# Re-placing routing pieces, row scatters, biases and output copies in a two-layer kernel

**Profile.** One profiled execution on the slowest core, in us unless ns is written; L12 is line 12 of the kernel. 1 busy time (PEld: TensorE's weight loads), 2 busy tenths in 40 slices (PEclk: granted clock), 3 DMA queues, 4 the chain that ended last, 5 costly groups with the idle time before them and its releaser, 6 DMA issues.

```text
span 783.1 us, 13894 instructions
## 1 busy us (share of the span) xinstructions
PE 719.0 (92%) x5093; PEld 571.3 (73%) x5093; DVE 558.5 (71%) x1173; ACT 380.0 (49%) x732; POOL 345.6 (44%) x337
## 2 busy tenths in 40 slices
PE   3789998999999899999899999888999979999996
PEld 2578874598877278887448876636899968888885
DVE  6776995466697748589756789747775679786755
ACT  4345127634424835512664441285476655364563
POOL 5454134452323525413444338743042678644433
PEclk9999999999999999999999999999999999999998
DMA  6812000100100100200010042210476641100000
GB/s 198 294 69 79 1 1 4 60 1 9 68 1 4 59 2 1 76 1 1 3 59 1 1 162 88 75 43 1 143 246 236 191 123 28 54 1 28 1 28 28
DMA packets 32195, 48.35 MB, mean 62 GB/s; under 512 B 3648, under 2 KB 26752, under 8 KB 31872
## 3 DMA queue, kind: packets, MB, share of 16 engines
q1 hardware_dynamic: 28048, 38.18, 14.8%
q0 software_dynamic: 3072, 8.39, 3.4%
q10 hardware_dynamic: 1008, 0.88, 0.4%
HBM read 27.32 MB, written 19.92 MB: 60 GB/s over the span
## 4 chain that ended last, share of the span: by engine, by line
PE 59%; DVE 19%; POOL 7%; issue 6%; ACT 5%; DMA 2%; SPq 1%; DVEq 0%; POOLq 0%; ACTq 0%
PE PS L552 36%; PE PS L1970 3%; PE PS L1935 3%; PE PS L2101 3%; POOL x_sort L963 2%; PE PS L1956 2%; PE PS L2078 2%; ACT union L1470 2%; POOL hid_l L648 2%; POOL union L1114 2%; PE PS L1920 2%; PE PS L1933 2%; DVE acc L657 1%; DVE hid_t L643 1%; DVE mx L1737 1%
## 5 line engine op out<-in xcount | busy, mean ns | idle before, releaser
L648 POOL TENSOR_TENSOR hid_l<-hid_t,hid_h 128x512 fp32r<-128x512 f32 x64 | 89.0, 1391 | 185.0 <-ACT hid_h L638 184.8
L552 PE MATMUL PS<-xTh,Wh 128*128 128x512 f32 x256 | 110.6, 432 | 3.0 <-ACT hid_t L632 1.7
L1737 DVE TENSOR_REDUCE mx<-PS 128x1 f32<-128x384 f32 (+3 forms) x176 | 102.6, 635 | 14.2 <-PE PS L1935 13.7
L638 ACT ACTIVATE hid_h<-hid_t 128x512 fp32r<-128x512 f32 x64 | 40.3, 630 | 135.5 <-DVE hid_t L643 135.5
L552 PE MATMUL PS<-xTh,Wl 128*128 128x512 f32 x256 | 101.9, 398 | 0.0
L552 PE MATMUL PS<-xTl,Wh 128*128 128x512 f32 x256 | 101.3, 396 | 0.0
L552 PE MATMUL PS<-Wh,hid_h 128*128 128x256 f32 x256 | 78.7, 308 | 5.8 <-POOL hid_l L648 5.8
L632 ACT ACTIVATE hid_t<-PS 128x512 f32<-128x512 f32 x64 | 37.9, 593 | 87.9 <-PE PS L552 87.8
L1470 ACT ACTIVATE union<-PS 128x512 f32<-128x512 f32 (+1 forms) x144 | 68.1, 567 | 16.1 <-PE PS L1956 15.8
L643 DVE TENSOR_TENSOR hid_t<-hid_t,PS 128x512 f32<-128x512 f32 x64 | 43.9, 685 | 43.2 <-PE PS L552 43.0
L552 PE MATMUL PS<-Wl,hid_h 128*128 128x256 f32 x256 | 73.2, 286 | 0.0
(11 more groups left out here) (318 smaller groups left out, 1923.2 us busy)
## 6 DMA issues: line engine op xcount, KB each, us to landing
wraw<-w_ffn_dram SPq DMA_DIRECT2D x8, 768.0 KB, 4.8
wraw<-x_sort SPq DMA_DIRECT2D x24, 256.0 KB, 3.2
y_sort<-oTs SPq DMA_DIRECT2D x24, 256.0 KB
x_sort<-oTs SPq DMA_DIRECT2D x1, 4096.0 KB, 15.7
unit_raw<-w_moe_dram SPq DMA_DIRECT2D x1, 3072.0 KB, 11.5
acc<-x_dram SPq DMA_DIRECT2D x4, 512.0 KB, 7.5
x_sort<-oTs SPq DMA_DIRECT2D x1, 2048.0 KB, 21.5
out_dram<-yout SPq DMA_DIRECT2D x4, 512.0 KB, 2.9
```

Source lines behind the costliest of these rows:

```text
L552: ins = eng.matmul(psum, lhs, rhs, start=first and n == 0, stop=last and n == 3 * len(pairs) - 1)
L638: eng.activation(hid_h[n % 2][m][:, :], hid_t[h % 2][:, :], ACT.Copy).then_inc(XS["hi_done"], 1)
L648: eng.tensor_tensor(hid_l[n % 2][m][:, :], hid_t[h % 2][:, :], hid_h[n % 2][m][:, :].bitcast(F32), ALU.subtract).then_inc(XS["lo_done"], 1)
L1737: emptied(dve.tensor_reduce(mx[:, t, h:h + len(heads)], bank[:, 0:len(heads) * w].rearrange("p (j q) -> p j q", q=w), AX.X, ALU.max), RING ...
```

**Old kernel.**

| | before |
|---|---|
| median of 3 runs | 786.17 us |
| lowest to highest | 784.23 to 787.71 us |
| profiled execution, its own time | 784.81 us |
| its span | 783.1 us |
| TensorE (PE) busy | 719.0 us, 92% |
| VectorE (DVE) busy | 558.5 us, 71% |
| ScalarE (ACT) busy | 380.0 us, 49% |
| GpSimd (POOL) busy | 345.6 us, 44% |
| granted TensorE clock, mean | 0.986 |

**Task.**

```python
x = L0_attn_x                                   # (4, 512, 256)
xn = _layernorm(x)
x = x + _L0_attn_ref(xn, ...) + _L0_ffn_ref(xn, ...)
xn = _layernorm(x)
x = x + _L1_attn_ref(xn, ...) + _L1_ffn_ref(xn, ...)

# _L0_attn_ref: causal attention, 16 heads of 16, then
top_scores, top_idx = jax.lax.top_k(softmax(hm @ gate_w), 2)
moe_out = sum(expert_outs[tok, top_idx] * top_scores / sum(top_scores))
# _L0_ffn_ref, for 7 routed experts and a shared one
output += silu(x @ W1[e]) * (x @ Wg[e]) @ W2[e] * w_e
# _L1_attn_ref
vk = einsum('bhen,bhdn->bhed', v_pad, relu(k)); out = (vk @ relu(q)) / last_row
# _L1_ffn_ref
h = relu(x @ w1)**2; y = (h * rsqrt(mean(h**2) + eps)) @ w2
```

**Patch.** Lists and tables of places change, and six functions with them. In the second pass the pieces of the choice ("sel") come at pieces 8, 11 and 13 instead of 15, 17 and 19 (the output copies of VectorE stand at 18, 29 and 40), and ternary, unit and weight pieces move around them. Of 24 row scatters of the last body 20 stay in the first pass, at a wider spacing, and 4 go behind the second pass. One expert step of the last body goes from the first pass to the place between the maxima and the second pass. In the front the first gate activation goes ahead of the exponential, and two products go into `dve_route`. Two of four combines of batch 1 go around the normalisation of batch 0, the reciprocal root of which has 12 gathers ahead of it instead of 14. In layer 2 the biases of batch 0 are added earlier, the sums of squares stand ahead of the last product, and the output is stored in two halves.

```diff
--- before.py
+++ after.py
@@ -99,15 +99,15 @@
 
 
 
-LAYER2 = ([("wt", 1)] + [("cmb", t) for t in range(NT)] + [("stats", 0), ("wt", 2), ("wt", 3)]
+LAYER2 = ([("wt", 1)] + [("cmb", t) for t in range(2, NT)] + [("stats", 0), ("wt", 2), ("wt", 3)]
           + [("kv", 0), ("kv", 1), ("kv", 2), ("h", 0), ("kv", 3), ("cmn", 0), ("cmn", 1), ("hi", 0), ("h", 1)]
           + [("lo", 0), ("q", 0), ("norm", 0)]
-          + [("hi", 1), ("h", 2), ("lo", 1), ("y", 0), ("q", 1), ("hi", 2), ("cmn", 2), ("wt", 4), ("vk", 0), ("h", 3), ("lo", 2)]
+          + [("hi", 1), ("bias", 0), ("bias", 1), ("h", 2), ("lo", 1), ("y", 0), ("q", 1), ("hi", 2), ("bias", 2), ("bias", 3), ("cmn", 2), ("wt", 4), ("vk", 0), ("h", 3), ("lo", 2)]
           + [("y", 1), ("tx", 0), ("hi", 3), ("o1", 0), ("o1", 1), ("h", 4), ("tl", 0), ("lo", 3), ("y", 2)]
-          + [("o1", 2), ("o1", 3), ("bias", 0), ("hi", 4), ("bias", 1), ("h", 5), ("lo", 4), ("tx", 1), ("y", 3)]
-          + [("ot", 0), ("ot", 1), ("hi", 5), ("bias", 2), ("h", 6), ("tl", 1), ("lo", 5), ("y", 4)]
-          + [("bias", 3), ("hi", 6), ("h", 7), ("lo", 6), ("pr", 0), ("y", 5), ("hi", 7), ("pr", 1), ("lo", 7)]
-          + [("y", 6), ("pr", 2), ("pr", 3), ("y", 7), ("sum", 0), ("fin", 0)])
+          + [("o1", 2), ("o1", 3), ("hi", 4), ("h", 5), ("lo", 4), ("tx", 1), ("y", 3)]
+          + [("ot", 0), ("ot", 1), ("hi", 5), ("h", 6), ("tl", 1), ("lo", 5), ("y", 4)]
+          + [("hi", 6), ("h", 7), ("lo", 6), ("pr", 0), ("y", 5), ("hi", 7), ("pr", 1), ("lo", 7)]
+          + [("y", 6), ("pr", 2), ("pr", 3), ("sum", 0), ("y", 7), ("fin", 0)])
 RING2 = Ring(5, [(s, "act" if s[0] in ("kv", "q") else "dve") for s in LAYER2
                  if s[0] in ("kv", "q", "vk", "h", "o1", "ot", "pr")])
 KEEP = 3
@@ -121,13 +121,14 @@
 PLACES = dict(w2=32, start=1, qkv=1, rope=4, split0=6, split1=4, qt=(2, 5, 7), p1=(1, 3, 6, 9),
               skip=(), inside=1, negm=3, nt=3, av=1, ot=1, ao=1, wo=1)
 POS_AT = {1: 0, 3: 1, 5: 2}
-PLACES_LAST = dict(PLACES, skip=(20,), inside=-1, negm=2, nt=2, ao=2, wo=3)
-SENT_AT = {4 + (i * 17) // 10: i for i in range(TOP * NT * EARLY)}
+PLACES_LAST = dict(PLACES, skip=(20, 31), inside=-1, negm=2, nt=3, ao=2, wo=3)
+SENT_FIRST = 20
+SENT_AT = {4 + (i * 20) // 10: i for i in range(SENT_FIRST)}
 FIRST_AT = {8: "c1", 18: "c2", 22: "c3"}
-TERN_AT = {3: ("tern", 0), 6: ("tern", 1), 9: ("tern", 2), 21: ("tern", 3), 27: ("tern", 4), 30: ("tern", 5)}
-SEL_AT = {15: ("sel", 0), 17: ("sel", 1), 19: ("sel", 2)}
-UNIT_AT = {3: ("us", 0), 13: ("us", 3), 25: ("us", 4), 33: ("us", 5), 42: ("us", 6)}
-WEIGH_AT = {23: ("wt", 0), 25: ("wt", 1), 32: ("wt", 2), 37: ("wt", 3), 39: ("wt", 4)}
+TERN_AT = {3: ("tern", 0), 6: ("tern", 1), 19: ("tern", 2), 21: ("tern", 3), 31: ("tern", 4), 33: ("tern", 5)}
+SEL_AT = {8: ("sel", 0), 11: ("sel", 1), 13: ("sel", 2)}
+UNIT_AT = {3: ("us", 0), 13: ("us", 3), 22: ("us", 4), 33: ("us", 5), 36: ("us", 6)}
+WEIGH_AT = {23: ("wt", 0), 25: ("wt", 1), 35: ("wt", 2), 41: ("wt", 3), 42: ("wt", 4)}
 TERN_GROUPS = [range(0, 22), range(22, 43), range(43, 2 * NG)]
 
 
@@ -201,7 +202,9 @@
     experts(places["av"])
     body += [("av", s) for s in range(HQ - AV_LAG, HQ)]
     body += [("mw", e) for e in UNITS_LATE]
+    body += [("sc", i) for i in range(SENT_FIRST, SENT_FIRST + 2)]
     experts(places["ot"])
+    body += [("sc", i) for i in range(SENT_FIRST + 2, TOP * NT * EARLY)]
     for t in range(NT):
         body.append(("ot", t))
     body += [("ml", e) for e in UNITS_LATE[:1]]
@@ -237,7 +240,7 @@
             stage.append(("wq", i - 5))
         stage += {19: [("tt", 0)], 20: [("tt", 1)], 24: [("tt", 2)]}.get(i, [])
         stage += {14: [("wt", 0)], 21: [("cmb", 0), ("cmb", 1)], 22: [("st", 0), ("st", 1), ("cmb", 2)], 23: [("st", 2), ("cmb", 3)],
-                  24: [("st", 3), ("stats", 0)], 25: [("norm", 0)],
+                  24: [("st", 3), ("stats", 0)], 25: [("cm1", 0), ("norm", 0), ("cm1", 1)],
                   26: [("tx", 0), ("tx", 1), ("tt", 3)]}.get(i, [])
     return stage
 
@@ -1257,6 +1260,7 @@
             link(eng.tensor_tensor(mine, logits, bias, ALU.add))
             link(eng.tensor_reduce(small[:, :], glog[:, :, 0:E], AX.X, ALU.max))
             eng.tensor_tensor(glog[:, :, 0:E], glog[:, :, 0:E], row(small[:, :]), ALU.subtract).then_inc(log_out, 1)
+            between(-5)
             eng.wait_ge(exp_ready, 1)
             link(eng.tensor_reduce(small[:, :], gexp[:, :, 0:E], AX.X, ALU.add))
             link(eng.reciprocal(small2[:, :], small[:, :]))
@@ -1268,9 +1272,9 @@
             lower = tri_s[:, 0:E, 0:E].rearrange("p (o i) j -> p o i j", o=1).to_broadcast([P, T, E, E])
             eng.tensor_tensor(c0, other, mine, ALU.is_gt)
             link(eng.tensor_tensor(c1, other, mine, ALU.is_equal))
-            between()
             link(eng.tensor_tensor(c1, c1, lower, ALU.mult))
             link(eng.tensor_tensor(c0, c0, c1, ALU.add))
+            between(-2)
             link(eng.tensor_reduce(gsc[:, :, 0:E], c0, AX.X, ALU.add))
             link(eng.scalar_tensor_tensor(out=comb[0][:, :, 0:E], in0=gsc[:, :, 0:E], scalar=top - 0.5,
                                           in1=gexp[:, :, 0:E], op0=ALU.is_lt, op1=ALU.mult))
@@ -1378,9 +1382,12 @@
                 if i >= 3:
                     sp_keep(sp, i - 3)
             for b in range(B):
-                sp.wait_ge(y_out, b + 2)
-                sp.dma_start(out[b].rearrange("(t p) d -> p t d", p=P), yout[:, :, :]).then_inc(stored, 16)
-            sp.wait_ge(stored, 16 * B)
+                for half in range(2):
+                    sp.wait_ge(y_out, 2 * b + half + 2)
+                    tiles = slice(half * NT // 2, (half + 1) * NT // 2)
+                    sp.dma_start(out[b].rearrange("(t p) d -> p t d", p=P)[:, tiles, :], yout[:, tiles, :])\
+                        .then_inc(stored, 16)
+            sp.wait_ge(stored, 32 * B)
 
 
         @block.scalar
@@ -1416,8 +1423,9 @@
             act.wait_ge(late_in, 80)
             act.activation(gh[1][:, :, :], gate1, ACT.Copy).then_inc(gate1_set, 1)
             act_logits(act)
+            expert_step(FFN_FIRST[0], "act", act, 0)
             act_route(act)
-            for k in FFN_FIRST:
+            for k in FFN_FIRST[1:]:
                 expert_step(k, "act", act, 0)
             act.wait_ge(rstd_ready, B + 1)
             for b, last in bodies():
@@ -1600,10 +1608,10 @@
                         .then_inc(w2_split, 1)
             for i in range(TOP * NT):
                 pool_gather(pool, 0, i)
-            for i in range(6):
+            for i in range(4):
                 pool_gather(pool, 1, i)
             pool_rstd(B + 1, 0)
-            for i in range(6, TOP * NT):
+            for i in range(4, TOP * NT):
                 pool_gather(pool, 1, i)
             pool.wait_ge(dn_full, PAIRS)
             pool.memset(bd[:, :, :], 0.0)
@@ -1671,9 +1679,7 @@
             dve_low(dve, 0, 2)
             dve_low(dve, 0, 3)
             dve.wait_ge(late_in, 80)
-            dve_route(dve, link, lambda: expert_step(-5, "dve", dve, 0))
-            for k in FFN_FIRST[2:]:
-                expert_step(k, "dve", dve, 0)
+            dve_route(dve, link, lambda k: expert_step(k, "dve", dve, 0))
             for b, last in bodies():
                 chain = Chain(dve, dve_body1, CHAIN1 * b)
                 for name, k in BODY1[b]:
@@ -1791,6 +1797,8 @@
                     route_step("dve", dve, B - 1, name, k, link)
                 elif name == "cmb":
                     dve_combine(dve, 0, k, link)
+                elif name == "cm1":
+                    dve_combine(dve, 1, k, link)
                 elif name == "st":
                     link(dve.bn_stats(st6[:, k, :], acc[:, k, :]))
                 elif name == "stats":
@@ -1852,7 +1860,7 @@
                         if k == 0:
                             dve.wait_ge(biased, NT * (b + 1))
                             if b > 0:
-                                dve.wait_ge(stored, 16 * b)
+                                dve.wait_ge(stored, 32 * b)
                         emptied(dve.tensor_tensor(yout[:, k, :], bank[:, 0:D], acc[:, NT * b + k, :],
                                                   ALU.add), RING2, 1, (name, k))
                     elif name == "fin":
@@ -1868,7 +1876,8 @@
                             ins = dve.scalar_tensor_tensor(
                                 out=yout[:, t, :], in0=YB[t // 2][:, t % 2 * D:(t % 2 + 1) * D],
                                 scalar=rs2[:, t:t + 1], in1=yout[:, t, :], op0=ALU.mult, op1=ALU.add)
-                        ins.then_inc(y_out, 1)
+                            if t % 2 == 1:
+                                ins.then_inc(y_out, 1)
             assert chain.n == CHAIN2, chain.n
 
 
@@ -2091,7 +2100,7 @@
                         if (b, k) == (0, 0):
                             pe.wait_ge(dn_out, PAIRS)
                         if k == 0:
-                            pe.wait_ge(y_out, b + 1)
```

(1 more changed line is left out.)

**Forecast.** The prediction took TensorE, busy 92% of the span, to set the pace, with 64 us of gaps. Its terms made 11.6 us, cut to two thirds, 8 us, for waits returning on VectorE: 778.2 us, range 773.5 to 784.0.

**Effect.** Faster: a run takes 0.97% less time than it did.

| | before | changed |
|---|---|---|
| median | 785.64 us (5 runs) | 777.47 us (5 runs) |
| lowest to highest | 784.23 to 787.71 us | 776.90 to 779.79 us |
| profiled execution, span | 783.1 us | 775.2 us |
| TensorE busy | 719.0 us | 716.3 us |
| span less TensorE busy | 64.1 us | 58.9 us |

The ratio of the times is 0.9903, with a 95% interval of 0.9886 to 0.9920: about 1% faster. Of the 7.9 us between the two profiled spans, 5.2 us are TensorE standing idle for less long. The other 2.7 us are TensorE being busy for less long with the same 5093 matmuls.

A forecast was written before the change was run, and what follows sets the result against it.

The forecast's parts named there:

- time comes only out of TensorE's gaps: Whole kernel: TensorE sets the pace, busy 92% of the span, so time can come only from its 64 us of gaps.
- 2.5 for the sends: Last body: four row sends moved behind the second pass, 5.1 us of GpSimd, where it is idle; 2.5 us gained.
- 1.2 for the step: Last body: one expert step moved into the 2.1 us wait for the maxima's copy; 1.2 us gained.
- The way to the slower side: Late sends delay the low part, table switches hold the front, VectorE takes regained slots: 789 us; chance of slower 0.06.
- The front: Front: earlier gate activation and two products inside the routing remove waits of 1.7 and 1.4 us; 2.5 us despite table switches.
- The second wait I had counted: Front: a TensorE wait of 1.4 us, to be taken away by the reordering there.
- The second passes: Second pass: choice, ternary and weight pieces go around the output copy, waited for 6.0 us; 2 us gained.
- The reciprocal root: Layer 2: with 12 gathers ahead it starts at once, not 1.8 us late; 0.9 us after a 1.0 us combine.
- the combines out of the way: Layer 2: combines no longer delay the first hidden products, whose low part TensorE awaits 1.9 us; 1.5 us gained.
- the earlier biases: Layer 2: adding the biases earlier brings 0.5 us.
- The last copy: End of the kernel: halving the last output copy brings 0.5 us.

**Why the time came out as forecast, and which steps did not.**

The forecast was 778.2 us in a range of 773.5 to 784.0; measured were 777.47, against 785.64 before. The direction held, and so did the largest place, the last body. That time comes only out of TensorE's gaps did not hold: the gaps gave 5.2 us, and the total was met only with a term that I had not counted. So the closeness of the total is in part luck.

**Main cause.** The kernel is faster mainly because TensorE waits less: it idles 5.2 us less in the profiled execution (64.1 to 58.9 us). The largest part lies in the last of the four bodies (attention and expert steps of one batch): its two passes over the scores have 9.66 us of idle TensorE before and 6.91 after, 2.75 us less. With all 24 row sends of GpSimd and the moved expert step both put back into the first pass, 2.6 us of it returned and the kernel took 781.67 us. With only the sends put back, idle time grew by 1.3 us and TensorE waited 1.3 us again for the low part of a hidden tile (what is left when its rounded high part is taken off), which stood in GpSimd's queue; with only the step put back, idle time grew by 1.6 us and it waited 1.8 us for the copy of the maxima. I had forecast 3.7 us, 2.5 for the sends and 1.2 for the step: the mechanism was right, the sends were put too high and the step a little too low. I also let the sends end at 498 us; they ran on to 505.6 us before, so that the queue reached across the end of the first pass. The way to the slower side that I had named, the four late sends holding up the low part ahead of the output projection, did not come: TensorE waits 1.0 us for it before and after, and the last body's second pass takes 34.31 us with late sends and 34.33 us without.

**The clock, not counted.** TensorE is busy 2.7 us less for the same matmuls, 0.55 us of it in the front, where the clock is full in both. Before had five stretches of 3.4 us at 1.2 GHz within its work, the changed kernel three, and each costs up to 1.5 us (70.17 against 71.68 us for the same stage). Over 47 timed executions of the eight kernels, the time within one kernel rises by 0.56 us for each 0.001 of mean granted clock that is lost. Corrected with that to a clock of 0.990, the kernel before takes 783.5 us (16 runs, clock 0.9855, mean 786.1) and the changed one 777.7 (5 runs, clock 0.9894, mean 778.1). So about 5.8 of the 8.0 us remain at an equal clock, and about 2.2 us go with the higher clock. The correction is a fit over few runs, not a measurement, and single times still scatter by about 0.8 us around it. Corrected in the same way, putting a part back costs 1.8 us for the last body (0.8 for the sends alone, 0.5 for the step alone), 1.7 for the front, 0.4 for the places of the second pass and 0.2 for the combines. The order is that of the traces, but the values under 1 us are not told from none, and the four parts make only 4.1 of the 5.8 us; in idle time the four add up to 5.7 us, more than the 5.2 that went.

The falls are of two kinds. Three of the five before begin behind long waits of TensorE: 1.9 us for the copy of the maxima (fall at 511.2 us), 2.2 us for the normalised rows of batch 0 (630.7) and 1.8 us for a low part of layer 2 (664.8). In the changed kernel these waits are 0.2, 1.3 and at most 0.7 us, and no fall stands there. With the combines put back, the low part was waited for 2.2 us again and the clock fell right behind that. With the expert step or the whole last body put back, the 1.8 or 1.9 us for the maxima returned and no fall came there. So shorter waits probably are a reason for the fewer falls, and the higher clock then belongs in part to the change (0.983 to 0.988 in 16 executions before, 0.987 to 0.992 in five after); this is argued from single executions and not shown. The other falls, two before and all three after, come amid work. In body 1 of the changed kernel TensorE was busy 17.1 of the 18.0 us from 170 to 188 us, with no wait over 0.7 us, and the clock fell from 2.4 to 1.2 GHz there. Such waits in body 0 (0.7 and 0.5 us) were followed by no fall. The Trainium skill ("TensorE: Matmul & The Clock Gate", Part 1) says that the clock follows how busy TensorE has lately been; the falls behind the long waits agree, and for those amid work the rows do not show why one of two like gaps is followed by a fall.

**The front, mis-sized.** I had forecast 2.5 us for the first gate activation ahead of the exponential and two products inside the routing; measured were 1.9 (45.69 to 43.79), and 2.0 came back with the old front. That run's median was 777.40 us all the same, with a clock of 0.992 to 0.994. The wait for the gate activation went from 1.7 to 0.6 us. The second wait I had counted, 1.4 us for a copy of the projections, is still 1.2 us. Of the two more table loads of 1.28 us the first fell into idle time of ScalarE; the front is shorter in spite of the other. The Trainium skill ("ScalarE: Activation LUTs", What ACT_TABLE_LOAD costs) gives 1.28 us for the load and 1.38 us for a drain beside it. The load agrees. For the drain the trace has no room: the first load begins 0.02 us behind the activation ahead of it and its own activation starts 0.01 us behind the load, and the measurement decides.

**The second passes, mis-sized.** I had forecast 2 us for choice, ternary and weight pieces that go around VectorE's output copies; measured are 0.7: with the old tables put back, body 0 took 0.9 us and body 3 0.45 us more, bodies 1 and 2 and one batch of layer 2 less. The 6.0 us of waits for the copy, summed over all four bodies, could not be read as time to be had: with the old tables they are 6.0 us and with the new ones 5.3, and the waits for GpSimd's selects, which the same matmuls need, go from 6.7 to 6.2. The pieces that moved away from the copy run beside selects, as some did before: the 64 selects take 54.0 us in all with the old tables and 55.6 with the new. In body 1 of the changed kernel, GpSimd's selects and VectorE's ternary pieces:

```profile
257.71 0.63 POOL L1596 TENSOR_SCALAR_AFFINE_SELECT union<-union 128x512 f32<-128x512 f32 x1 [0.89 <-ACT union L1478]
258.69 1.56 POOL L1596 TENSOR_SCALAR_AFFINE_SELECT qkv<-qkv 128x512 f32<-128x512 f32 x1 [0.35 <-ACT qkv L1478]
260.20 1.95 POOL L1596 TENSOR_SCALAR_AFFINE_SELECT union<-union 128x512 f32<-128x512 f32 x1
```

```profile
257.78 1.97 DVE L947 TENSOR_TENSOR turned<-turned 128x1344 bf16<-128x1344 bf16 x1
259.68 1.98 DVE L949 SCALAR_TENSOR_TENSOR turned<-turned 128x1344 bf16<-128x1344 bf16 x1
```

The select that begins just ahead of a ternary piece takes 0.63 us; the two that begin while one runs take 1.56 and 1.95 us and end 0.5 us behind it. In body 0 the same move freed a select: before, the one at 127.05 us took 2.05 us beside a ternary piece, its counterpart at 125.16 us takes 0.63, although two later ones take 2.01 and 1.86. TensorE's waits for selects in that body fell from 2.3 to 1.1 us. The Trainium skill ("GPSIMD Engine Reference", Key points) says that GpSimd shares its SBUF interfaces with VectorE and contends with VectorE instructions that have two SBUF inputs; the ternary pieces have two, and the rows agree.

**Layer 2, one term met and one mis-sized.** The reciprocal root before the normalisation of batch 0 begins 0.1 us behind its input instead of 1.8, and the stage before it is 0.93 us shorter (forecast 0.9); with the old order of gathers and combines only 0.47 us of that came back. The 2.0 us forecast for the combines out of the way and the earlier biases were not there: idle TensorE fell from 5.16 to 4.97 us between the normalisation and the variance of batch 0, and to put the combines back cost 0.33 us of it. The biases were not tried alone. TensorE's wait for the first low part went from 1.9 to 0.5 us, but a wait of 1.0 us before the attention product of batch 0 came up in its place. With the combines back the first wait was 2.2 us and the second was gone. I had read the 1.9 us without asking what waits next.

**The last copy, wrong.** I had forecast 0.5 us for the last output store in two halves; measured was none. From the last variance to the end the kernel takes 6.80 us before and 6.81 after. The store did get earlier: its last half lands 2.2 us after its issue instead of 2.9, and 1.7 us before the end of the span instead of 0.9. But the end does not wait for it. It comes 0.23 us behind a drain instruction of GpSimd, which is issued beside that engine's last computation and takes 6.37 us; both numbers are the same in all eight kernels, and why the drain takes that long no trace shows. Changed, then before (duration in ns, start in us):

```profile
L262 POOLq DRAIN  x1: 6370/6370/6370, 768.6 to 768.6; - x1
```

```profile
L259 POOLq DRAIN  x1: 6370/6370/6370, 776.5 to 776.5; - x1
```

It ends at 774.9 us of a span of 775.2 and at 782.8 of 783.1. The step that failed is that the last store was taken for what ends last; it was not so in the kernel before either.

**The discount, too mild.** From 11.6 us of terms I took about two thirds, 8 us. The idle time that went was 5.2 us, under half. The rest of the 7.9 to 8.2 us measured is TensorE being busy for less long, most of it at the higher clock.

**What to carry to other kernels.**

Put a price on a wait only after asking which wait stands right behind it: here the waits for the output copies and for the first low part were replaced in part by others on TensorE. Before believing a difference of under 1%, split it into TensorE's busy and idle time: where the same matmuls take less busy time, look at the granted clock of each stage, as medians of a few runs carry it along. In this kernel, moving work between queues paid where a full queue (GpSimd's with 24 sends) held up what TensorE waited for and the work went to where that engine had idle time.

**What the runs showed that I had not expected.**

- A kernel that is 2 us longer in one stage can have the same median as another, by a clock that is 0.004 higher on average (0.993 against 0.989).
- TensorE's clock fell to half two to five times within the work of one execution of 780 us, for 3.4 us each (once for 6.8 us). Some falls came behind waits of 1.8 to 2.2 us, others amid work in which it waited at most 0.7 us at a time.
- The span ends 0.23 us behind a drain of 6.37 us on GpSimd; the last store has landed 0.9 us before the end even undivided.
- A select of 0.63 us on GpSimd takes up to 2.05 us if it begins while VectorE works on bf16 rows of 1344 to 1408 elements.
- A table load of 1.28 us on ScalarE cost nothing where it fell into time in which the engine had nothing to do (the load at 28.26 us in the changed kernel).
